# Feed-forward output product in three fp16 products instead of one fp32 product, in a fused attention, feed-forward and long-convolution kernel

## The chip, the cores and the metric

The kernel runs on the eight NeuronCores of one Trainium2 chip. A core has TensorE (PE, matmuls), VectorE (DVE), ScalarE (ACT), GpSimd (POOL) and a queue engine SyncE (SP) that here issues most of the DMAs. Each engine runs its own instruction list in order; semaphores join them. Two cores share one image of the batch of four: both compute everything up to the channel mix for the whole image, and each computes half of the output's channels. The metric is the device time of the slowest core in microseconds.

## The reference

```python
# layer 0, convolutional attention over 7x7 windows, 8 heads
x = x + L0_conv(gn(x))
# layer 1 on tokens, width 128
t = t + L1_attn(ln(t))
t = t + L1_ffn(ln(t))        # long convolution by FFT, not touched here
# L1_attn(x):
attn = quantum_attn(x, theta)              # products of cosines
x1 = layernorm(x + attn, gamma1, beta1)
q = cos(phi) * cos(x1[..., :8])            # 8 numbers a token
h = relu(einsum('bsq,fq->bsf', q, w1) + b1)      # 2048 hidden units
ffn = einsum('bsf,ef->bse', h, w2) + b2          # the product that is changed
return layernorm(x1 + ffn, gamma2, beta2)
```

All inputs and outputs are fp32.

## The kernel before, in words

The program has five stages: `prepare` (weights, masks and layouts, until about 39 us), `strips` (until about 660 us), `spectrum`, `channel_mix` and `inverse`. The diff touches `prepare` and `strips` and the class `Filters` that works inside `strips`.

`prepare` brings `w1`, `b1` and `w2` in by DMA. TensorE turns `b1` and `w2` (lines 199 and 202), ScalarE copies the turned `w2` out as fp32 `tok["w2T"]` (line 249). VectorE splits `w1` with `b1` appended into three bf16 parts and stacks them (`three_parts`, lines 318 to 322), TensorE turns the stack (line 208) and ScalarE copies it out as `tok["w1s"]` (line 252).

`strips` goes through the image in eight strips of 8 rows (512 tokens, `STOK`). It is software-pipelined over strips: step `i` runs the windowed attention of strip `i`, the middle part (`mid`: first norm, cosines, second norm) of strip `i-1`, the hidden layer of the feed-forward of strip `i-2` (`ffn`), and the last outputs and the final norms of strip `i-3` (`fin`). After the eighth strip three drain steps (`pe_drain`, `act_drain`, `dve_drain`) run what is left. Each engine has its own function for a step; the order of the work is written out by hand in ten slots `u` = 0 to 9.

In slot `u` TensorE computes the scores (line 520), turns the probabilities of slot `u-1` in two parts (line 537), computes two hidden tiles (`pe_hidden`, line 591, 54 rows by 128 columns of `w1s` against 512 tokens, bf16) into the one PSUM bank `psH`, and applies the probabilities of slot `u-2` (line 552). There are FT = 16 hidden tiles `f` of 128 units. `pe_output` (line 604) multiplies hidden tile `f` (four blocks of 128 tokens) by `w2T` in fp32 and adds up all 16 tiles in the bank `psF`; the dictionaries `OUT_EARLY` and `OUT_LATE` and `pe_project` say where: output 0 in slot 4, 1 and 2 in slot 5, 3 and 4 in slot 6, 5 in slot 7, 6 and 7 in slot 8, outputs 8 to 12 in the projection that opens the next step, and 13, 14, 15 in its slots 0, 1, 2.

ScalarE in slot `u` copies the first turned part (line 709), takes the relu of the even hidden tile from `psH` to the fp32 tile `h` (`act_relu`, line 732), copies the second turned part, takes four exponentials (line 701) and takes the relu of the odd hidden tile. The next hidden tile waits for the relu before, since both use `psH`.

VectorE in slot `u` masks the scores and takes their maximum (`dve_max`, line 804), and has the parts of `mid` and `fin` spread over the slots; in slot 2 it waits in `dve_mid3` (line 843) for the cosines. GpSimd makes the attention windows of a step, copies the strip's `t0` three times through its stages (`t0` to `t0m` to `t0g` to `t0f`, by `pool_copy`, line 431), takes the roots of the norms (`pool_root`, line 1012) and the polynomial of the cosines (`pool_cos`, lines 1017 to 1024), and chooses the core's half of the channels (`pool_choose`, lines 1029 and 1033).

`Filters` prepares the long convolution's matrices in the free slots of the first two strips; its scratch space is `h` and `late`, and its loads are issued by SP at the start of `strips`.

Of the kernel before, what the change touches and what calls it, by code (L numbers as in the profile page):

```python
# [75 lines left out]
def prepare(nc, pers, tok, x, wq, wk, wv, rel_h, rel_w, phi_ffn, theta, w1, b1, w2, b2, g1, be1, g2, be2, sel):  # L76


    with ExitStack() as ctx:
# [24 lines left out]
        w1_in = sb("tw_w1", [P, FT, NQB + 1])  # L104
        b1_in = sb("tw_b1", [FT, P])
        rest = [sb(f"tw_rest{n}", [P, FT, NQB + 1]) for n in range(2)]
        part = [sb(f"tw_part{n}", [P, FT, NQB + 1], BF16) for n in range(3)]
        stack = sb("tw_stack", [P, FT, NST, NQB + 1], BF16)
        w2_in = sb("tw_w2", [P, FT, P])
# [3 lines left out]
        psW = [ctx.enter_context(nc.psum_tensor(f"tw_ps{n}", [P, 4, P], F32)) for n in range(6)]  # L113
# [3 lines left out]
        rows_in, w1_s, w2_s = sem("tw_rows_in"), sem("tw_w1_in"), sem("tw_w2_in")  # L117
# [4 lines left out]
        stacked, turned = sem("tw_stacked"), sem("tw_turned")  # L122
# [4 lines left out]
        def _(sp):  # L127
# [4 lines left out]
            sp.dma_start(w2_in[:], w2.rearrange("e (k f) -> e k f", f=P)).then_inc(w2_s, 16)  # L132
# [47 lines left out]
        def _(pe):  # L180
# [17 lines left out]
            pe.wait_ge(w1_s, 32)  # L198
            pe.transpose(psW[4][:, 0, 0:FT], b1_in[:], pers["ident"][0:FT, 0:FT]).then_inc(turned, 1)
            pe.wait_ge(w2_s, 16)  # L200
            for k in range(FT):
                mm = pe.transpose(psW[k // 4][:, k % 4, :], w2_in[:, k, :], pers["ident"][:])
            mm.then_inc(turned, 1)
            pe.wait_ge(stacked, 1)
            for k in range(FT):
                if k == 8:
                    pe.wait_ge(by_act, 4)
                mm = pe.matmul(psW[(4 + k // 4) % 6][0:KST, k % 4, :], stack[:, k].rearrange("p n q -> p (n q)"),
                               pers["identb"][:], start=True, stop=True)
                if k % 4 == 3:  # L210
                    mm.then_inc(turned, 1)

        @block.scalar
        def _(act):
# [6 lines left out]
            act.dma_start(b1_in[:], b1.rearrange("(k p) -> k p", p=P)).then_inc(w1_s, 16)  # L221
            act.dma_start(w1_in[:, :, 0:NQB], w1.rearrange("(k p) q -> p k q", p=P)).then_inc(w1_s, 16)
# [24 lines left out]
            act.wait_ge(turned, 2)  # L247
            for n in range(4):
                act.copy(tok["w2T"][:, 4 * n:4 * n + 4, :], psW[n][:]).then_inc(by_act, 1)
            for n in range(4):  # L250
                act.wait_ge(turned, n + 3)
                act.copy(tok["w1s"][:, 512 * n:512 * n + 512].rearrange("p (k f) -> p k f", f=P),
                         psW[(4 + n) % 6][0:KST, :, :]).then_inc(by_act, 1)
            act.wait_ge(by_act, 10)

        @block.vector
        def _(v):
# [91 lines left out]
ATT_LINKS, MID_LINKS, FIN_LINKS = 4, 41, 19  # L349


def strips(nc, pers, tok, keep, spectral, yv, x, u_dram, t_dram):

    with ExitStack() as ctx:
# [251 lines left out]
        def pe_step(pe, i, att=True, mid=True, ffn=True, fin=True, more=True):  # L608
# [35 lines left out]
            if fin:  # L644
                pe_back(pe, i - 3, att)
# [1368 lines left out]
```

## Time and profile before

| what | us |
|---|---|
| median of three runs (lowest, highest) | 992.21 (991.55, 996.34) |
| the profiled execution, its time | 995.38 |
| its span from first to last instruction, slowest core (core 2) | 993.7 |
| busy: PE, DVE, ACT, POOL | 826.0, 639.5, 513.4, 501.5 |
| line 604 (the changed product), PE busy, 1024 records | 156.3 |
| line 732 (relu), ACT busy, 128 instructions | 75.6 |

The profile is that of one execution on the slowest core. A matmul in fp32 leaves two records, so 1024 records of line 604 are 512 products. The end of a matmul's record is modelled and includes the time for it to run through the array, so what a group occupies is read from the distance between the starts of groups, not from its duration. Line 604 is the costliest of PE's lines, but the shares of the whole span are averages over stages with different limits; the stages are read by windows of time.

### The profile page before, as it was taken

What the parts mean: (1) busy time and instruction counts of PE and PEld (TensorE: products, weight loads), DVE (VectorE), ACT (ScalarE), POOL (GpSimd) and SP (SyncE); (2) the same over time, 40 slices, a digit from 0 to 9 for tenths busy, and PEclk for the clock granted to TensorE, in tenths of its full rate; (3) what the DMA queues carried; (4) which work ended last, traced back from release to release, by engine and by line L of the source; (5) the groups of instructions that cost most, each with busy time, mean ns of one, the idle gap of its engine ahead of it and who ended that gap; (6) DMA issues with size and microseconds to landing.
All of it is one profiled execution on the core that took longest, in us unless ns stands there. A gap on an engine that the chain in (4) does not pass through costs nothing. (4 is left out here: it accounts for less than half of the span.)

```text
span 993.7 us, 25615 instructions; the slowest of 8 cores (982.9 to 993.7 us)
## 1 busy us (share of the span) xinstructions
PE 826.0 (83%) x10080; PEld 672.5 (68%) x10080; DVE 639.5 (64%) x2188; ACT 513.4 (52%) x1205; POOL 501.5 (50%) x631
## 2 busy tenths in 40 slices
PE   0688969999999899998999886907998998989854
PEld 0466746757878577686786654707888888888754
DVE  3447485252466663665645735434999999999982
ACT  2354344365473755637546431204777777777740
POOL 4110152243625537245273363220999999999970
PEclk9775755659999899799997877957999999999996
DMA  6252140000001001010000000016000100000002
GB/s 152 78 144 45 43 60 12 1 2 13 1 2 29 1 3 28 1 28 1 2 18 1 8 11 6 20 31 209 15 12 8 13 7 13 8 11 9 10 10 49
DMA packets 45048, 27.62 MB, mean 28 GB/s; under 512 B 31344, under 2 KB 40704, under 8 KB 44416
## 3 DMA queue, kind: packets, MB, share of 16 engines
q1 hardware_dynamic: 41936, 25.18, 11.2%
q8 instruction: 80, 1.31, 0.5%
q10 hardware_dynamic: 2992, 0.80, 0.5%
q14 instruction: 40, 0.33, 0.1%
HBM read 19.10 MB, written 4.78 MB: 24 GB/s over the span
## 5 line engine op out<-in xcount | busy, mean ns | idle before, releaser
L1814 DVE SCALAR_TENSOR_TENSOR cm_A<-cm_ring,s_V,cm_A 128x256 f32<-128x256 f32 x336 | 160.1, 476 | 0.6
L604 PE MATMUL st_psF<-k_w2T,st_h 128*128 128x128 f32 x1024 | 156.3, 304 | 0.5 <-DVE st_late L879 0.5
L1814 DVE SCALAR_TENSOR_TENSOR cm_B<-cm_ring,s_V,cm_B 128x256 f32<-128x256 f32 x320 | 152.3, 476 | 0.0
L604 PEld LDWEIGHTS st_psF<-k_w2T,st_h 128*128 128x128 f32 x1024 | 136.7, 210 | 20.9 <-issue 19.9
L804 DVE CUSTOM_DVE_ANT_0 st_Sm<-st_psS,k_mask 128x196 f32<-128x196 f32 x256 | 77.0, 356 | 93.1 <-PE st_psS L520 85.2
L709 ACT COPY st_PT<-st_psT 98x512 f32<-98x512 f32 x128 | 74.9, 585 | 111.2 <-PE st_psT L537 111.0
L1870 POOL TENSOR_TENSOR cm_PA<-cm_PA,cm_ZA 128x512 f32<-128x512 f32 x80 | 102.1, 1277 | 52.2 <-ACT cm_ZB L1751 52.2
L537 PE MATMUL st_psT<-k_ident,st_Pr 128*98 128x128 f32 x512 | 100.8, 331 | 18.9 <-ACT st_PT L709 15.4
L1663 PE MATMUL cm_ring<-s_mhl,cm_X1hi 128*128 128x128 f16 (+1 forms) x1152 | 102.6, 218 | 14.7 <-DVE cm_B L1814 13.5
L1663 PE MATMUL cm_ring<-s_mhl,cm_X0hi 128*128 128x128 f16 (+1 forms) x1152 | 102.8, 219 | 12.1 <-DVE cm_B L1814 11.3
L701 ACT ACTIVATE st_Pr<-st_Sm,st_nmax 128x196 f32<-128x196 f32 x256 | 96.3, 449 | 14.1 <-DVE st_nmax L804 14.0
L1870 POOL TENSOR_TENSOR cm_PB<-cm_PB,cm_ZB 128x512 f32<-128x512 f32 x80 | 102.5, 1281 | 0.0
L1663 PEld LDWEIGHTS cm_ring<-s_mhl,cm_X1hi 128*128 128x128 f16 x1152 | 85.9, 98 | 23.4 <-DVE cm_B L1814 22.1
L1751 ACT ACTIVATE cm_ZA<-cm_ring,s_V 128x256 f32<-128x256 f32 x160 | 76.2, 476 | 48.0 <-PE cm_ring L1663 48.0
L537 PEld LDWEIGHTS st_psT<-k_ident,st_Pr 128*98 128x98 f32 x512 | 65.0, 151 | 52.8 <-issue 39.1
L1663 PEld LDWEIGHTS cm_ring<-s_mhl,cm_X0hi 128*128 128x128 f16 x1152 | 87.2, 99 | 19.4 <-DVE cm_B L1814 18.2
L1663 PE MATMUL cm_ring<-s_mhl,cm_X0lo 128*128 128x128 f16 (+1 forms) x576 | 98.3, 219 | 0.0
L1663 PE MATMUL cm_ring<-s_mhl,cm_X1lo 128*128 128x128 f16 (+1 forms) x576 | 97.8, 218 | 0.0
L732 ACT ACTIVATE st_h<-st_psH 128x512 f32<-128x512 f32 x128 | 75.6, 591 | 36.8 <-PE st_psH L591 36.7
L552 PEld LDWEIGHTS st_psO<-st_V,st_PT 98*64 98x64 f32 x2048 | 80.5, 161 | 18.1 <-issue 15.9
L552 PE MATMUL st_psO<-st_V,st_PT 98*64 98x17 f32 x2048 | 86.9, 229 | 0.0
L1751 ACT ACTIVATE cm_ZB<-cm_ring,s_V 128x256 f32<-128x256 f32 x160 | 76.2, 476 | 0.0
(322 smaller groups left out, 1506.1 us busy)
## 6 DMA issues: line engine op xcount, KB each, us to landing
pr_x<-in_x_dram SPq DMA_DIRECT2D x4, 512.0 KB, 10.3
st_strip<-in_x_dram SPq DMA_DIRECT2D x8, 256.0 KB, 3.4
s_f<-table_f SPq DMA_DIRECT2D x1, 2048.0 KB, 9.9
st_h<-in_L_ffn_M_phi_plus_dram SPq DMA_DIRECT2D x16, 128.0 KB, 3.1
st_h<-n_L_ffn_M_phi_minus_dram SPq DMA_DIRECT2D x16, 128.0 KB, 3.3
u_dram<-st_uhl SPq DMA_DIRECT2D x64, 32.0 KB
fw_u<-u_dram SPq DMA_DIRECT2D x8, 256.0 KB, 6.8
s_f2g<-table_f SPq DMA_DIRECT2D x1, 2048.0 KB, 13.9
```

The source lines that it names most:

```text
L537: mm = pe.transpose(psT[0:HALF, (2 * n + hf) * P:(2 * n + hf + 1) * P], Pr[u % 2][:, 2 * part + n, HALF * hf:HALF * hf + HALF], pers["iden ...
L552: mm = pe.matmul(psO[64 * q:64 * q + 64, (HC + 1) * g:(HC + 1) * (g + 1)], PT[s][:, 2 * j + hf, 64 * q:64 * q + 64], V[:, 2 * (2 * r + q) ...
L604: mm = pe.matmul(psF[:, r * P:(r + 1) * P], h[:, f, r * P:(r + 1) * P], tok["w2T"][:, f, :], start=(f == 0 and r == 0), stop=(f == FT - 1) ...
L701: ins = act.activation(Pr[s][:, j, :], Sm[s][:, j, :], ACT.Exp, scale=-1.0, bias=nmax[s][:, j:j + 1])
L709: act.copy(PT[u % 2][:, 4 * part:4 * part + 4, :].rearrange("p w c -> p (w c)"), psT[0:HALF, :])\
L732: act.activation(h[:, 2 * u + n, :], psH[:], ACT.Relu).then_inc(S[("relu_even", "relu_odd")[n]], 1)
L804: ins = v.tensor_tensor_reduce(Sm[s][:, j, :], psS[j][:, 0:KEYS], pers["mask"][:], -1.0, 3.0e38, ALU.add, ALU.min, nmax[s][:, j:j + 1])
L1663: mm = pe.matmul(out[:, 2 * q + v, 0:EH * n], X[blk % 2][hx][:, q ^ r, v].rearrange("d j b -> d (j b)"), mhl[:, hm, r, k:k + n, :].rearran ...
L1751: ins = act.activation(t[:, i, :].rearrange("p (s e) -> p s e", s=4), term(ring[g % NRING][:], i), ACT.Copy, scale=V[:, v, r, blk, k + i:k ...
L1814: v.scalar_tensor_tensor(out=sums(s), in0=term(z, i), scalar=value, in1=so_far, op0=ALU.mult, op1=ALU.add).then_inc(d_summed, 1)
L1870: pool.tensor_tensor(s[:], s[:], z[:], ALU.add).then_inc(p_summed, 1)
```

## The change

The output product is made of three fp16 products: the high half of `h` with the high half of `w2`, high with low, and low with high. ScalarE takes the relu of each hidden tile twice, once to fp16 (`h[:, 0]`) and once in fp32 to one of NFULL = 3 rotating tiles; the low half is their difference (`make_low`), taken by VectorE in the slots (`LOW_AT`: tiles 2u-2 and 2u-1 in slot `u`) and by GpSimd in the drain (`pool_drain`). A relu waits for the low half three tiles before it, and each output waits for its low half. `w1` is scaled for each hidden unit by 1024 over a bound of that unit, `w2` by the bound and a common scale; the gain is taken back in `dve_fin1`. The preparation of `w1`, `b1` and `w2` moves from `prepare` to the first strip (`FeedForwardWeights`). The three copies of `t0` on GpSimd are gone: `t0` rotates over four buffers. In the drain the hidden tiles rotate over the four banks `psS`.

`FeedForwardWeights` works so: at the end of the first projection TensorE turns `w2` in sixteen fp32 transposes through `psF` and `psH` (`pe_turn`); ahead of slot 0 VectorE does eight small operations and `three_parts` on `w1`, then four multiplications of the turned `w2` by the bounds and the maximum over the result (`dve_first`); in slots 1 to 4 TensorE turns the stack of `w1` parts, four bf16 matmuls a slot, and ScalarE copies them out; in slot 4 VectorE does four operations on one column and the two halves of `w2`, 128 x 2048 each.

```diff
@@ prepare: gone from TensorE, ScalarE and VectorE
-            for k in range(FT):
-                mm = pe.transpose(psW[k // 4][:, k % 4, :], w2_in[:, k, :], pers["ident"][:])
...
-            act.wait_ge(by_act, 10)
+            act.wait_ge(by_act, 2)
...
-            three_parts(v, ch, w1_in[:], [t[:] for t in rest], [t[:] for t in part])
@@ pe_output
-            pe.wait_ge(S[("relu_even", "relu_odd")[f % 2]], 8 * k + f // 2 + 1)
+            pe.wait_ge(S["h_lo"], FT * k + f + 1)
             for r in range(NPAIR):
-                mm = pe.matmul(psF[:, r * P:(r + 1) * P], h[:, f, r * P:(r + 1) * P], tok["w2T"][:, f, :],
+                for m, (hh, hw) in enumerate(((0, 0), (0, 1), (1, 0))):
+                    mm = pe.matmul(psF[:, r * P:(r + 1) * P], h[:, hh, f, r * P:(r + 1) * P], tok["w2T"][:, hw, f, :],
@@ act_relu
+            wait(act, "h_lo", FT * k + f + 1 - NFULL)
+            full, bank = h_full[(FT * k + f) % NFULL], psS[f % 4] if drain else psH
+            wait(act, "ffn_done", FT * (k - 1) + f + 1)
-            act.activation(h[:, 2 * u + n, :], psH[:], ACT.Relu).then_inc(S[("relu_even", "relu_odd")[n]], 1)
+            act.activation(h[:, 0, f, :], bank[:], ACT.Relu).then_inc(S["h_hi"], 1)
+            act.activation(full, bank[:], ACT.Relu).then_inc(S[("relu_even", "relu_odd")[n]], 1)
@@ dve_step
+                if ffn:
+                    for f in LOW_AT[u]:
+                        make_low(v, i - 2, f)
+        def make_low(eng, k, f):
+            eng.wait_ge(S["h_hi"], FT * k + f + 1)
+            eng.wait_ge(S[("relu_even", "relu_odd")[f % 2]], 8 * k + f // 2 + 1)
+            eng.tensor_tensor(h[:, 1, f, :], h_full[(FT * k + f) % NFULL], h[:, 0, f, :], ALU.subtract).then_inc(S["h_lo"], 1)
@@ GpSimd in the drain (k: a = 5, b = 6, c_ = 7)
+            pool_mid_root(pool, roots, c_, 0)
+            pool_cos_a(pool, roots, arg[:], turns[:], c[:], 2 * c_ + 1)
+            pool_lows(pool, b, range(0, 2))
+            pool_cos_b(pool, roots, turns[:], c[:])
+            pool_lows(pool, b, range(2, 5))
+            pool_cos_c(pool, roots, turns[:], c[:])
+            pool_lows(pool, b, range(5, 11))
+            pool_mid_root(pool, roots, c_, 1)
+            pool_lows(pool, b, range(11, 14))
+            pool_phase_cos(pool, roots, c_)
+            pool_lows(pool, b, range(14, FT))
+            pool_fin_root(pool, roots, a, 0)
+            pool_lows(pool, c_, range(0, 4))
+            pool_choose(pool, a)
+            pool_lows(pool, c_, range(4, 6))
+            pool_fin_root(pool, roots, a, 1)
+            pool_lows(pool, c_, range(6, 10))
+            pool_fin_root(pool, roots, b, 0)
+            pool_lows(pool, c_, range(10, 14))
+            pool_choose(pool, b)
+            pool_lows(pool, c_, range(14, FT))
+            pool_fin_root(pool, roots, b, 1)
+            pool_fin_root(pool, roots, c_, 0)
+            pool_choose(pool, c_)
+            pool_fin_root(pool, roots, c_, 1)
@@ FeedForwardWeights, in the first strip
+        sp.dma_start(self.w1_in[:, :, 0:NQB], w1.rearrange("(k p) q -> p k q", p=P)).then_inc(self.S["w1_in"], 16)
+        sp.dma_start(self.b1_in, b1.rearrange("(k p) -> p k", p=P), allow_slow_non_contiguous=True).then_inc(self.S["w1_in"], 16)
...
@@ FeedForwardWeights.pe_turn, in its loop over the sixteen fp32 transposes
+            if n >= 2:
+                pe.wait_ge(S["w2_kept"], n - 1)
...
@@ FeedForwardWeights.dve_first, for n in range(4)
+            v.wait_ge(S["w2_turned"], n + 1)
+            v.tensor_tensor(self.w2h[:, 4 * n:4 * n + 4, :], self.banks[n % 2][:].rearrange("f (k e) -> f k e", e=P),
+                            self.bound[:, 4 * n:4 * n + 4].unsqueeze(2).to_broadcast([P, 4, P]), ALU.mult)\
...
+        v.tensor_reduce(self.mx[:, 0:1], self.w2h.rearrange("f k e -> f (k e)"), AX.X, ALU.max, apply_absolute_value=True)\
...
@@ FeedForwardWeights, VectorE in slot 4
+            v.tensor_scalar(self.tok["w2T"][:, 0], self.w2h, mx[:, 2:3], None, ALU.mult).then_inc(S["split"], 1)
+            v.scalar_tensor_tensor(out=self.tok["w2T"][:, 1], in0=self.w2h, scalar=mx[:, 2:3], in1=self.tok["w2T"][:, 0],
+                                   op0=ALU.mult, op1=ALU.subtract).then_inc(S["split"], 1)
```

## Rows read from the trace of the kernel before

**Rows 1.** Busy time by stretch, core 2: us, busy by engine (records), clock, DMA.
```profile
57.20:124.00 66.80, 58.57 (x659) 43.74 (x643) 41.35 (x174) 28.34 (x65) 7.01 (x15) 0.59 0.27 59
...
264.20:324.00 59.80, 57.48 (x712) 44.71 (x696) 37.35 (x164) 35.60 (x78) 27.41 (x44) 1.00 0.06 13
324.00:387.40 63.40, 60.23 (x712) 46.48 (x696) 37.26 (x164) 35.78 (x78) 29.87 (x45) 0.95 0.05 12
387.40:452.70 65.30, 61.78 (x712) 47.73 (x696) 37.22 (x164) 35.77 (x78) 29.88 (x45) 0.92 0.05 12
452.70:515.00 62.30, 59.06 (x712) 45.88 (x696) 37.19 (x164) 35.82 (x78) 29.87 (x45) 0.97 0.04 8
```

**Rows 2.** Timeline of PE, fourth strip: start, us, line, what [idle before].
```profile
275.15 0.59 PE L520 MATMUL st_psS<-st_K,st_Q 32*64 32x196 f32 x16
...
279.01 0.59 PE L520 MATMUL st_psS<-st_K,st_Q 32*64 32x196 f32 x16
...
289.10 0.59 PE L520 MATMUL st_psS<-st_K,st_Q 32*64 32x196 f32 x16
...
294.51 0.59 PE L520 MATMUL st_psS<-st_K,st_Q 32*64 32x196 f32 x16
...
309.79 1.14 PE L604 MATMUL st_psF<-k_w2T,st_h 128*128 128x128 f32 x8
310.77 0.98 PE L473 MATMUL st_psH<-k_xpad,k_LB 128*128 128x32 f32 x8
```

**Rows 3.** Timeline of PE in the channel mix, fp16 products of 128x128.
```profile
700.42 0.28 PE L1663 MATMUL cm_ring<-s_mhl,cm_X0hi 128*128 128x128 f16 x2
...
700.59 0.28 PE L1663 MATMUL cm_ring<-s_mhl,cm_X0hi 128*128 128x128 f16 x2
```

**Rows 4.** Timeline of ACT, slots 3 and 4 of the fourth strip.
```profile
276.35 0.59 ACT L709 COPY st_PT<-st_psT 98x512 f32<-98x512 f32 x1
276.83 0.60 ACT L732 ACTIVATE st_h<-st_psH 128x512 f32<-128x512 f32 x1
...
278.22 1.50 ACT L701 ACTIVATE st_Pr<-st_Sm,st_nmax 128x196 f32<-128x196 f32 x4
279.62 0.58 ACT L732 ACTIVATE st_h<-st_psH 128x512 f32<-128x512 f32 x1
```

**Rows 5.** Timelines of DVE and of PE, slots 2 to 4 of the fifth strip.
```profile
334.44 2.16 DVE L843 TENSOR_TENSOR st_c<-st_c 128x64 f32<-128x64 f32 x7 [2.98 <-POOL st_c L1024]
...
339.92 0.96 PE L520 MATMUL st_psS<-st_K,st_Q 32*64 32x196 f32 x16 [1.02 <-DVE st_nmax L804]
```

**Rows 6.** Timelines of DVE and of ACT at the end of prepare.
```profile
33.84 0.19 DVE L318 COPY tw_w<-tw_ps 128x16 f32<-128x16 f32 x1
...
36.20 0.28 DVE L324 TENSOR_TENSOR k_b<-k_b,k_be 128x128 f32<-128x128 f32 x1
...
37.03 2.03 ACT L252 CAST k_w1s<-tw_ps 54x512 bf16<-54x512 f32 x4 [5.56 <-PE tw_ps L208]
```

**Rows 7.** Groups of DVE by line: count, busy us, mean ns, idle before.
```profile
L905 DVE TENSOR_TENSOR st_late<-st_late 128x512 f32<-128x512 f32 x8 | 5.5, 692 | 0.3
...
L1426 DVE TENSOR_REDUCE fi_mx<-st_h 128x1 f32<-128x2304 f32 x1 | 2.6, 2553 | 0.0
```

**Rows 8.** Timelines of DVE and POOL, from the last attention output to the last `dve_fin1`.
```profile
567.98 0.29 DVE L820 TENSOR_TENSOR st_t<-st_at,st_xt 128x128 f32<-128x128 f32 x1
...
588.38 1.27 POOL L1023 TENSOR_TENSOR st_c<-st_c,st_turns 128x512 f32<-128x512 f32 x1
...
645.37 0.69 DVE L879 TENSOR_TENSOR st_late<-st_psF,st_late 128x512 f32<-128x512 f32 x1 [4.84 <-PE st_psF L604]
```

**Rows 9.** Timelines of DVE and POOL, one operation of DVE alone and beside GpSimd.
```profile
607.95 1.12 DVE L780 TENSOR_SCALAR st_late<-st_late,st_mvf,st_vf 128x128 f32<-128x128 f32 x4 [1.47 <-POOL st_vf L1012]
...
613.98 1.04 POOL L1029 TENSOR_TENSOR st_late<-st_late,k_half 128x512 f32<-128x512 f32 x1
...
614.04 2.37 DVE L780 TENSOR_SCALAR st_late<-st_late,st_mvf,st_vf 128x128 f32<-128x128 f32 x4 [1.48 <-POOL st_vf L1012]
```

More of the change, by code:

```diff
@@ L103, in prepare @@
         ph = sb("pr_ph", [P, 3, NQB])
[L104 to L109, printed above, removed]
         th = sb("tw_th", [P, NQB])
@@ L643, in pe_step @@
                     filters.pe(pe, 10 * i + u)
+                if i == 0:
+                    weights.pe(pe, u)
             if fin:
@@ L973, in dve_step @@
                     dve_out(v, ach, i, 3)
+                if i == 0:
+                    weights.dve(v, u)
                 if i < 2:
@@ new lines, in pool_choose, with pool_mid_root, pool_fin_root, pool_step @@
+            pool.tensor_tensor(half[:, :, 0, :], half[:, :, 0, :], half[:, :, 1, :], ALU.add).then_inc(S["t_chosen"], 1)
+        def pool_mid_root(pool, ch, k, n):
+            pool_root(pool, ch, "mid", mvm, vm, 2 * k + n + 1)
+        def pool_fin_root(pool, ch, k, n):
+            pool_root(pool, ch, "fin", mvf, vf, 2 * k + n + 1)
+        def pool_step(pool, roots, i, mid=True, ffn=True, fin=True, more=True):
+            pool_windows(pool, i)
+            if mid:
+                pool_mid_root(pool, roots, i - 1, 0)
+            for u in range(10):
+                if mid and u == 0:
+                    pool_cos_a(pool, roots, arg[:], turns[:], c[:], 2 * i - 1)
+                    pool_cos_b(pool, roots, turns[:], c[:])
+                    pool_cos_c(pool, roots, turns[:], c[:])
+                if mid and u == 3:
+                    pool_mid_root(pool, roots, i - 1, 1)
+                if mid and u == 5:
+                    pool_phase_cos(pool, roots, i - 1)
+                if fin and u == 5:
+                    pool_fin_root(pool, roots, i - 3, 0)
+                if fin and u == 8:
+                    pool_fin_root(pool, roots, i - 3, 1)
+            if fin:
+                pool_choose(pool, i - 3)
@@ L1078, in _ @@
             sp_load(sp, 0)
+            weights.load(sp, w1, b1)
             filters.load(sp, *spectral)
@@ L1118, in _ @@
             pool.wait_ge(S["one"], 1)
-            run(pool, lambda eng, i, **parts: pool_step(eng, roots, i, **parts), lambda eng, i, **parts: pool_step(eng, roots, i, att=False, more=False, **parts))
+            run(pool, lambda eng, i, **parts: pool_step(eng, roots, i, **parts), lambda eng, i, **parts: None)
+            pool_drain(pool, roots)
 KF = 16
```

258 lines of the change are left out of this document (169 added, 89 removed).

## The prediction, made before the changed kernel was run

> **What bounds the kernel now.** I read the list of cores first (eight spans within 1.1%, so nothing sits in one core), then the busy time by stretch, then the timelines of the engines in one strip, in the first strip and in the drain. In the channel mix nothing changes, so only prepare, the strips and the drain count.
>
> In the steady strips [rows 1] TensorE is busy for 57.5 of 59.8 us in the fourth strip; VectorE for 37.4, ScalarE for 35.6, GpSimd for 27.4. That strip runs at full clock (2.4 GHz). The next three have the same instructions and take 63.4, 65.3 and 62.3 us, with a mean granted clock of 0.95, 0.92 and 0.97, so at times at 1.2 GHz. What goes ahead of the fall is in [rows 5]: VectorE waits 2.98 us for the cosines of GpSimd, TensorE therefore waits 1.02 us for VectorE's maximum, and the scores at 339.92 are the first at half speed (0.96 us against 0.59 in [rows 2]). A slot without an output takes 3.86 us from scores to scores (275.15 to 279.01), one with two outputs 5.41 (289.10 to 294.51) [rows 2]. So TensorE bounds the slots with outputs; in the others it is coupled to ScalarE.
>
> **One output on TensorE.** Between two groups of projection one output of four fp32 products takes 0.98 us (309.79 to 310.77) [rows 2]. In the channel mix three fp16 products of the same shape, each with its own weights, start 0.17 us apart [rows 3], 0.057 us each; twelve take 0.68. An output gets 0.30 us cheaper, the 128 of them 38 us if TensorE were the limit everywhere. Below: 0.98 again (nothing saved) if the mix of stationary operands broke that pace; nothing in the rows says so.
>
> **ScalarE in a slot.** A copy takes its place for 0.48 us (276.35 to 276.83), the four exponentials for 1.40 (278.22 to 279.62) [rows 4]. A slot now has two copies, two relus and the exponentials, about 3.35 us; two relus more make 4.3. The chain of a slot is then: hidden tile 0.15 us after the last relu, two relus on it, the second copy, 1.40 of exponentials, two relus. I get 4.43 us for a slot with no output, 4.62 with one (the output delays the second turn), and for two outputs TensorE's own 5.41 less 0.60, with 0.04 of waiting, 4.85. Slots 1 to 7 have one output four times, none once, two twice: now 4 x 4.5 (my estimate, from the same chain with one relu and 0.98) + 3.86 + 2 x 5.41 = 32.7; then 4 x 4.62 + 4.43 + 2 x 4.85 = 32.6. So in the slots the gain on TensorE is eaten by ScalarE. Slot 0 and the opening relus cost 0.9 more, the last outputs in slot 8 give 0.3 back, and outputs 8 to 12 in the projection, where ScalarE has room, give 5 x 0.31 = 1.55. A strip at full clock: 0.95 us less.
>
> **VectorE in a strip.** Sixteen low halves at 0.69 us [rows 7] are 11 us, 48 of 60 busy. In slots 2 to 4 it is full: a maximum 1.2, two lows 1.4 and the mid or fin part of 4.3, 2.6 and 2.9 (the timeline of that strip) make 17.9 us against 13.7 of three slots, with some 4 us of lead. Beside GpSimd's elementwise work the same four operations took 2.37 us instead of 1.12 [rows 9], and the first lows run beside its cosines. I take 1.0 us a strip for maxima that come late, in bounds of 0 and 2.5. The three copies of t0 vanish from GpSimd, so the cosines come some 3 us earlier: the wait of 2.98 goes, and with it TensorE's 1.02 [rows 5], in four strips.
>
> **The clock in a strip.** The 3.86 us slot becomes 4.43 with 1.1 us in which TensorE waits for ScalarE, in pieces of half a microsecond, and there are 8 us between output 15 and output 0. Before, 1.02 of waiting at that place was enough [rows 5]. So I expect the clock to fall in slots 3 and 4 in every one of the five strips. Before, a fall cost on average 63.7 - 59.8 - 1.0 = 2.9 us [rows 1]. ScalarE's longer slots hide a part of slow matmuls, the outputs hold the array for less time; I take 2.8. The fourth strip: -0.95 + 1.0 + 2.8 = +2.9; the fifth to eighth: -0.95 - 1.0 + 1.0 - 0.1 = -1.05 each. The five: -1.3. The third strip has 13 cheaper outputs with the projection behind it, -3.9, and 1.4 of ScalarE in slots that were short: -2.5.
>
> **Prepare.** It ends with ScalarE's copies at 39.06. What leaves VectorE is 33.84 to 36.20 [rows 6]; then it ends at about 34.4, and nothing else is later: -4.6. Its cover (the DMA of w2, now waited for by SP) had landed before w2 was turned, ahead of these rows. If VectorE's part at 33.84 had been covered by something else, the gain would be nothing.
>
> **First strip.** (a) TensorE turns w2 in front of the xpatch turn; groups 3 and 4 wait for VectorE's multiplications: 2.6. (b) VectorE has four multiplications at 0.69 and a maximum over 2048 columns, 2.55 x 2048/2304 = 2.3 [rows 7], ahead of its first score: 1.8 beyond (a). (c) Sixteen turns of the stack at half clock (the strip's mean is 0.59 [rows 1]), twice 0.057 each: 1.8, on TensorE, which is the limit there. (d) In slot 4 VectorE has two passes over 2048 columns and small ones, 4.5 us, of which the idle time hides about half: 2.0. Together +8.2, in bounds of 3 (VectorE's parts hidden) and 11 (w1 and b1 land late: two DMAs of short rows are put in front of the filters' loads on SP's queue; the matrices they delay are used 20 us later). If nothing hides (d), 10.7.
>
> **Drain.** From the last attention output at 568.27 to the last dve_fin1 at 645.37 are 77.1 us [rows 8]. A low on GpSimd is priced by a product of two tensors, 1.27 us [rows 8], 1.3 with its gap; the bounds are 1.04 [rows 9] and 1.5. Fourteen lows stand before or in the chain that makes the last strip's hidden input: 5 inside the cosines (+6.5), 6 behind them where GpSimd had 4.3 us free (+3.5), 3 more (+0.9); the copy is gone (-1.25): +9.7. Then the outputs of the last strip, which waited for TensorE, come with the lows: these 16, two roots and two chooses take 31 us where TensorE took 38.7, and VectorE must finish the strip before: -5.8. VectorE's operations beside GpSimd's lows stretch as in [rows 9], +3.4; the choose ahead of the last root +0.6, its stretching of the last scaling gone -1.2; two lows more before the last attention output +1.4. Sum +8.1, rounded down to +7.5 as part of the stretch lies under the lows; bounds +2 and +14.
>
> In sentences by themselves: the Trainium skill, "GPSIMD Engine Reference", section 3.1, gives 4497 ns for a sum of two fp32 tensors with 2048 columns on GpSimd. A quarter of it, 1.12 us, is an estimate from that page; by it the drain would come out some 2 us shorter. The trace's 1.27 is used.
>
> **The sum.** -4.6 + 8.2 - 2.5 - 1.3 + 7.5 = +7.3. The profiled execution has a span of 993.7 and 1.7 around it, 995.4; with the change 1002.7. The median of the runs is 992.2, 3.2 below; there it is 999.5.
>
> **Rivals.**
> A, the other side: the clock stays up in the strips. The wait for the cosines, the one long gap, is gone, and the new ones are short. The fourth strip bore waits in slots 1 to 3 at full clock [rows 1]. It decides from the point where slots 3 and 4 run at full clock in all strips: five times 2.8 less, 985.5, faster. Against it: TensorE was busy in [rows 5] but for about 1 us, and fell. By the Trainium skill, "TensorE: Matmul & The Clock Gate", section "HAM oscillation", long idle gaps between bursts are what throttles; with that rule alone this rival would be the likeliest, but the fall at 339.92 came without a long gap.
> B: the falls last longer, as fp16 outputs work the array for less time, and each strip is like the longest, 65.3 [rows 1], 2.7 more than mine: +13.5, 1013.
> C: VectorE and GpSimd don't hinder each other, lows on GpSimd cost 1.04. Five strips give 1.0 each, the drain 5.5: 989, no change.
>
> **Chances.** Mine 0.43, A 0.20, B 0.13, C 0.24. About 0.5% is what a measurement tells from no change: below 987.3 faster, above 997.2 slower. Of mine two thirds lie above and a tenth below; A is faster but for a tenth; C is mostly same. Faster 0.25, same 0.30, slower 0.45. The range reaches from A's lower side, with an easier drain, to B: 980 to 1013. My own case alone: 994 to 1007.
>
> **What would show it.** Right: ACT with 4.4 to 4.8 us a slot between its exponentials; a twelve-product output of 0.68 us; a granted clock below 1.00 in the fourth strip; no wait of line 843 for the cosines; strips starting at 35 us and the second strip's projection 3 to 4 us later than before; the drain from the last attention output to the last fin1 at 82 to 86 us. Wrong: steady strips under 60 us (A), a drain no longer than 77 (C), or a PE pace for fp16 far from 0.057.

## The result and the profile after

| | before | changed |
|---|---|---|
| median of four runs, us (lowest to highest) | 991.88 (991.5 to 996.34) | 1008.25 (1006.03 to 1010.88) |
| ratio, 95% interval | | 1.0156 (1.0116 to 1.0195) |
| profiled execution, its time | 995.38 | 1006.03 |
| its span, slowest core | 993.7 (core 2) | 1004.2 (core 1) |
| its span, mean of the eight cores | 988.2 | 991.4 |

The kernel got slower by 16 us. Some executions of any of these kernels, with or without the change, are some per cent longer with the cores of one die at a lower granted clock, and the times given here are medians of the executions without that. The first thing to see is that the mean core lost only 3.2 us in the profiled execution: the time is that of the slowest core, and the cores have drifted apart. The list of cores of the changed kernel (span, mean granted clock):

```profile
core 0: 1000.8 us, clock 0.850
core 1: 1004.2 us, clock 0.841
core 2: 986.0 us, clock 0.865
core 3: 985.2 us, clock 0.873
```

In its other three runs, too, the fastest core took 983.6 to 985.9 us and the slowest 1005.5 to 1009.1. All cores execute the same instructions.

The stages, from the timelines of all cores (a strip runs from one copy of `xt` on ScalarE to the next; strips are counted from 0 here, so the "fourth strip" of the prediction is strip 3):

| stretch | mean core before | mean core after | change | slowest core (2, then 1) |
|---|---|---|---|---|
| until strip 0's `xt` copy | 56.3 | 54.0 | -2.3 | -4.8 |
| strip 0 | 65.4 | 70.4 | +5.0 | +4.5 |
| strip 1 | 75.2 | 74.3 | -0.9 | -0.2 |
| strip 2 | 65.0 | 63.8 | -1.2 | +1.5 |
| strips 3 to 6 | 251.1 | 244.7 | -6.4 | +4.3 |
| strip 7, to the last attention output | 52.6 | 49.1 | -3.5 | -6.0 |
| from there to the last `dve_fin1` | 77.0 | 90.6 | +13.6 | +13.7 |
| the rest | 345.5 | 344.5 | -1.0 | -2.4 |
| sum | | | +3.3 | +10.6 |

Two things stand out: the drain is 13.6 us longer on every core, and strips 3 to 6 are shorter on most cores and longer on some.

Steady strips first. Busy time by stretch of the changed kernel (columns as in [rows 1]), two strips of core 2, then strips 3 to 6 of core 1:

```profile
320.50:380.30 59.80, 53.39 (x760) 40.34 (x760) 47.97 (x180) 43.31 (x94) 28.25 (x42) 1.00 0.05 13
380.30:440.10 59.80, 53.39 (x760) 40.35 (x760) 48.43 (x180) 43.31 (x95) 27.65 (x42) 1.00 0.06 13
```
```profile
264.60:328.40 63.80, 58.85 (x760) 43.92 (x760) 47.26 (x180) 43.29 (x94) 26.95 (x41) 0.89 0.05 12
328.40:388.30 59.90, 53.38 (x760) 40.34 (x760) 48.12 (x180) 43.38 (x95) 28.34 (x42) 1.00 0.05 13
388.30:455.90 67.60, 63.20 (x760) 46.93 (x760) 48.81 (x180) 43.38 (x95) 27.38 (x42) 0.82 0.05 12
455.90:519.70 63.80, 58.85 (x760) 43.96 (x760) 49.33 (x180) 43.30 (x95) 28.73 (x42) 0.89 0.03 8
```

A strip at full clock takes 59.8 us, as the fourth strip did in [rows 1], although TensorE is busy 4.1 us less in it (57.5 to 53.4) and ScalarE 7.7 us more. Of 32 strips (3 to 6 on eight cores) 24 take 59.7 to 60.8 us; the other eight 63.0 to 67.7, at a mean granted clock down to 0.82. Before, all 24 of the strips 4 to 6 took 61.4 to 66.6. So a fall of TensorE's clock to half speed (1.2 GHz) is now rarer and, where it comes, mostly longer. It hits single cores, and the slowest core is the one that it hit most often.

Here is TensorE in strip 5 of core 1, at the start of the fall (the output takes 1.46 us in place of 0.84), inside it and behind it, and then the same place in strip 5 of core 2, where the clock stays up:

```profile
397.60 0.39 PE L583 MATMUL st_psH<-k_qT,k_w1s 54*128 54x512 bf16 x1 [1.02 <-ACT fi_phis L731]
397.92 1.46 PE L597 MATMUL st_psF<-k_w2T,st_h 128*128 128x128 f16 x12
...
402.54 0.96 PE L501 MATMUL st_psS<-st_K,st_Q 32*64 32x196 f32 x16
...
415.73 0.96 PE L501 MATMUL st_psS<-st_K,st_Q 32*64 32x196 f32 x16
...
423.17 0.59 PE L501 MATMUL st_psS<-st_K,st_Q 32*64 32x196 f32 x16
```
```profile
389.66 0.39 PE L583 MATMUL st_psH<-k_qT,k_w1s 54*128 54x512 bf16 x1 [1.02 <-ACT fi_phis L731]
389.98 0.84 PE L597 MATMUL st_psF<-k_w2T,st_h 128*128 128x128 f16 x12
```

The fall begins about 10 us into the strip, in slot 2, and is over by slot 6: a clock of 0.82 over 67.6 us is about 24 us at half speed. Both cores wait the same 1.02 us ahead of that place, and it is TensorE's longest wait in nearly every one of the 32 strips, with a fall or without. So the length of the wait alone doesn't decide whether the clock falls.

ScalarE in slot 3 of strip 5, core 2:

```profile
391.78 1.50 ACT L696 ACTIVATE st_Pr<-st_Sm,st_nmax 128x196 f32<-128x196 f32 x4
393.19 0.58 ACT L730 ACTIVATE st_h<-st_psH 128x512 f16<-128x512 f32 x1
393.66 0.58 ACT L731 ACTIVATE fi_phis<-st_psH 128x512 f32<-128x512 f32 x1
394.14 0.58 ACT L704 COPY st_PT<-st_psT 98x512 f32<-98x512 f32 x1
394.73 0.60 ACT L730 ACTIVATE st_h<-st_psH 128x512 f16<-128x512 f32 x1
395.22 0.59 ACT L731 ACTIVATE fi_phis<-st_psH 128x512 f32<-128x512 f32 x1
395.70 0.59 ACT L704 COPY st_PT<-st_psT 98x512 f32<-98x512 f32 x1
396.16 1.52 ACT L696 ACTIVATE st_Pr<-st_Sm,st_nmax 128x196 f32<-128x196 f32 x4
```

Behind the exponentials the starts follow each other at 0.46 to 0.59 us with nothing between: ScalarE is full, and a slot without output takes 4.38 us (396.16 - 391.78). TensorE makes an output of twelve fp16 matmuls in 0.68 us (389.98 to 390.66 on the timeline, 0.98 before in [rows 2]).

The drain. Timeline of VectorE, core 2, and the group of GpSimd's lows (one a line: count, busy us, mean ns):

```profile
568.09 1.43 DVE L886 COPY st_late<-st_early 128x512 f32<-128x512 f32 x1
577.47 7.22 DVE L844 TENSOR_TENSOR st_early<-st_early 128x64 f32<-128x64 f32 x7 [7.95 <-POOL st_early L1046]
...
588.32 3.65 DVE L781 TENSOR_SCALAR st_early<-st_early,st_mvm,st_vm 128x128 f32<-128x128 f32 x4 [1.47 <-POOL st_vm L1026]
...
598.01 1.06 DVE L866 TENSOR_TENSOR st_fq<-st_fq,k_cosphi 128x32 f32<-128x32 f32 x1 [3.60 <-POOL st_fq L1046]
599.10 1.07 DVE L309 CAST st_qpart<-st_fq 128x32 bf16<-128x32 f32 x1
...
617.21 4.51 DVE L781 TENSOR_SCALAR st_late<-st_late,st_mvf,st_vf 128x128 f32<-128x128 f32 x4 [6.62 <-POOL st_vf L1026]
...
627.03 4.52 DVE L781 TENSOR_SCALAR st_late<-st_late,st_mvf,st_vf 128x128 f32<-128x128 f32 x4 [1.47 <-POOL st_vf L1026]
```
```profile
L1020 POOL TENSOR_TENSOR st_h<-fi_phis,st_h 128x512 f16<-128x512 f32 x32 | 36.9, 1177 | 2.5 <-ACT fi_phis L731 2.4
```

Seven multiplications of 64 columns that take 2.16 us by themselves (L843 in [rows 5]) take 7.22: six of the seven end 0.13 us after a low half of GpSimd (1.15 us) has ended, the seventh, with no low beside it, takes 0.27. The four of L781 take 3.65 and 4.5 instead of 1.12 [rows 9], and two of 32 columns 1.06 and 1.07 instead of 0.19.

### The profile page after: what moved, and what is told of

The parts are those of the page before. It is cut to its first block and busy times, and to the rows that moved or that the text cites. A ratio compares the mean times of both kernels' runs of the same rounds, so it can differ in the third digit from the quotient of the medians.

```text
span 1004.2 us, 27032 instructions; the slowest of 8 cores (984.9 to 1004.2 us)
## 1 busy us (share of the span) xinstructions
PE 807.1 (80%) x10594; PEld 646.2 (64%) x10594; DVE 728.8 (73%) x2301; ACT 572.9 (57%) x1329; POOL 520.6 (52%) x639
## 5 line engine op out<-in xcount | busy, mean ns | idle before, releaser
L597 PE MATMUL st_psF<-k_w2T,st_h 128*128 128x128 f16 x1536 | 121.8, 240 | 3.1 <-DVE st_late L880 2.1
L597 PEld LDWEIGHTS st_psF<-k_w2T,st_h 128*128 128x128 f16 x1536 | 104.4, 110 | 25.7 <-issue 20.5
L518 PE MATMUL st_psT<-k_ident,st_Pr 128*98 128x128 f32 x512 | 103.9, 339 | 21.2 <-ACT st_PT L704 18.5
L704 ACT COPY st_PT<-st_psT 98x512 f32<-98x512 f32 x128 | 75.1, 587 | 74.6 <-PE st_psT L518 72.7
L1838 PE MATMUL cm_ring<-s_mhl,cm_X1hi 128*128 128x128 f16 (+1 forms) x1152 | 102.7, 218 | 14.9 <-DVE cm_B L1989 13.7
L533 PEld LDWEIGHTS st_psO<-st_V,st_PT 98*64 98x64 f32 x2048 | 84.7, 168 | 18.6 <-issue 16.8
L533 PE MATMUL st_psO<-st_V,st_PT 98*64 98x17 f32 x2048 | 91.1, 233 | 0.0
L1025 POOL TENSOR_SCALAR st_vm<-st_mvm 128x4 f32<-128x4 f32 x16 | 3.7, 232 | 149.9 <-DVE st_mvm L774 149.9
```

The costliest lines, as they stand in the source:

```text
L518: mm = pe.transpose(psT[0:HALF, (2 * n + hf) * P:(2 * n + hf + 1) * P], Pr[u % 2][:, 2 * part + n, HALF * hf:HALF * hf + HALF], pers["iden ...
L533: mm = pe.matmul(psO[64 * q:64 * q + 64, (HC + 1) * g:(HC + 1) * (g + 1)], PT[s][:, 2 * j + hf, 64 * q:64 * q + 64], V[:, 2 * (2 * r + q) ...
L597: mm = pe.matmul(psF[:, r * P:(r + 1) * P], h[:, hh, f, r * P:(r + 1) * P], tok["w2T"][:, hw, f, :], start=(f == 0 and r == 0 and m == 0), ...
L704: act.copy(PT[u % 2][:, 4 * part:4 * part + 4, :].rearrange("p w c -> p (w c)"), psT[0:HALF, :])\
L1025: ch.link(pool.tensor_scalar(vv[:, 0], mv[:, :, 1], 1e-5, None, ALU.add))
L1838: mm = pe.matmul(out[:, 2 * q + v, 0:EH * n], X[blk % 2][hx][:, q ^ r, v].rearrange("d j b -> d (j b)"), mhl[:, hm, r, k:k + n, :].rearran ...
```

## The experiments

"Mean core" is the mean of the eight spans in the profiled execution.

### The drain: strip 6's low halves on VectorE

The edit, abridged:

```diff
 def dve_drain:
+                for f in range(0, 4): make_low(v, i - 2, f)
             dve_fin1(v, i - 3)
...
+                for f in range(4, 11): make_low(v, i - 2, f)
                 mid3, mid4
+                for f in range(11, 13): make_low(v, i - 2, f)
                 mid4c, mid5, keep_x1
+                for f in range(13, FT): make_low(v, i - 2, f)
 def pool_drain:
-            pool_lows(pool, b, ...)    # all five
```

> The changed kernel with the sixteen low halves of strip 6 taken by VectorE in the drain (four ahead of fin1, seven while it waits for the cosines, two behind the statistics, three ahead of mid6) instead of GpSimd; those of strip 7 stay on GpSimd. Theory (GpSimd's lows stretch VectorE's small operations, L844 x7 from 2.15 to 7.2 us, L781 x4 from 1.12 to 3.65): L844 x7 back at 2.15, the cosines 5.7 us earlier, from the last attention output to the last fin1 80 us instead of 90.6, time 998. If VectorE's lows beside the cosines run unhindered at 0.69 us: 77. Rival (the drain is long since TensorE runs it at half clock): the stretch stays over 86 us, time above 1004.

Measured: the stretch from the last attention output to the last `dve_fin1` is 79.1 us on the mean core, the mean core 977.0 instead of 991.4. VectorE in that kernel's drain, core 3:

```profile
559.61 4.82 DVE L1032 TENSOR_TENSOR st_h<-fi_phis,st_h 128x512 f16<-128x512 f32 x4
...
565.58 7.26 DVE L1032 TENSOR_TENSOR st_h<-fi_phis,st_h 128x512 f16<-128x512 f32 x7
575.82 2.15 DVE L844 TENSOR_TENSOR st_early<-st_early 128x64 f32<-128x64 f32 x7 [2.98 <-POOL st_early L1058]
...
582.24 1.12 DVE L781 TENSOR_SCALAR st_early<-st_early,st_mvm,st_vm 128x128 f32<-128x128 f32 x4 [0.93 <-POOL st_vm L1038]
```

L844 is back at 2.15, L781 at 1.12. The lows take 1.04 to 1.2 us each beside the cosines instead of 0.69, so they fill VectorE's wait and no more. The median is 995.6 us (ratio to before 1.000, 0.997 to 1.003): in the profiled execution seven cores took 972 to 978 and one, with long strips, 993.5.

### The drain: the low halves nearly left out

`pool_lows` takes one column instead of 512.

> The changed kernel with the low halves of the drain (strips 6 and 7) taken over one column instead of 512, so that the work of GpSimd there is left out. Theory: the stretch from the last attention output to the last fin1 falls from 90.6 to 75.6 by the four terms 5.65 (cosines), 5.1, 2.5 and 1.75 (VectorE beside the lows), and to about 71 as the last strip's outputs then follow ScalarE. Rival (only the lows that stand inside the cosines count): 85. Rival (half clock): 86 or more.

Measured: 66.5 us for the stretch, where 71 stood in the theory; the mean core 969.2, and the time 985.3 us (two runs, ratio 0.9914, 0.9887 to 0.9941). From the last attention output to strip 7's stacked inputs it takes 36.6 us (50.8 in the changed kernel, 37.0 before), from there to the last `dve_fin1` 29.9 (39.8, and 40.0 before). The mean granted clock over the stretch is 0.76 (core 4), against 0.71 in the changed kernel: TensorE runs at half clock for about half of it here too, with 24 us less, so the rival of the half clock falls. The kernel with one product below speaks against it as well: TensorE's clock over its drain is 0.52 and the stretch as long as in the changed kernel.

### The clock: spare work for TensorE

```diff
+        def pe_spare(pe, i, u):
+            if u >= 4:
+                return
+            if u < 2:
+                wait(pe, "out_read", 4 * i)
+            for _ in range(6):
+                pe.matmul(psO[:, 512 - 256:512], tok["w2T"][:, 0, 0, :], tok["w2T"][:, 1, 0:2, :].rearrange("f k e -> f (k e)"), start=True, stop=True)
...
+                if att and u % 2 == 1 and i >= 3:
+                    pe_spare(pe, i, u)
```

> The changed kernel with six spare fp16 matmuls (128 rows by 256 columns, constants, into unused columns of the bank psO) in each of slots 0 to 3 of strips 3 to 7: 0.64 us of TensorE a slot, where it waited about 1.1 us a slot for ScalarE. Theory (in the steady strips the clock falls because the array has too little work in slots 0 to 3, and stays low until the projection at the strip's end): strips 3 to 6 run at full clock on all cores, at 59.8 to 61 us each and none at 64 or 67; the mean core gains about 4 us, the slowest core some 15, near 992. Rival (the falls are the chip's answer to too much work, or come at random): as many falls as before or more, time 1008 or above.

Measured: all 32 strips 3 to 6 take 60.7 to 60.8 us, and none has a fall. Core 0, two of them:

```profile
327.60:388.40 60.80, 56.30 (x792) 42.39 (x799) 47.03 (x180) 43.34 (x94) 27.74 (x42) 1.00 0.06 13
388.40:449.10 60.70, 56.20 (x792) 42.29 (x792) 47.45 (x180) 43.23 (x94) 27.00 (x42) 1.00 0.05 13
```

The mean core stays as it was (991.6; each strip pays 1.0 us for the spare work), but the cores are within 986.7 and 995.7, and the median falls from 1008.3 to 996.9 (ratio to before 1.0034, 1.0018 to 1.0050). The spare matmuls, and no other change, took the falls away. They do two things at once: they are more work for the array, and they fill waits. TensorE's idle time in a strip goes from 6.4 us (59.80 less 53.39) to 4.5 (60.80 less 56.30), its longest wait from 1.02 to 0.83. This experiment can't tell the two apart. Nor did the theory have the end of a fall right: as shown above it is over by slot 6, long before the projection.

### The clock: two products left out

The kernel with spare work, with the high by high product alone: four matmuls an output instead of twelve.

> The same kernel with spare matmuls, with the high by high product alone: 4 matmuls an output instead of 12, 7.3 us of TensorE a strip left out, ScalarE and VectorE as they are. Read: strips 4 to 6 at full clock. Theory (TensorE is the limit in the projection, 5 outputs of 0.45 us, and in a part of the slots with two outputs): 57.5 to 58.5. Rival (TensorE is the limit nowhere in the slots): 60.3 in a strip with the projection's part hidden as well. Rival (TensorE everywhere): 53.5.

Measured: the slowest of all, 1024.2 us (one run), with a mean core of 1018.2. Core 4, strip 4:

```profile
331.80:401.40 69.60, 63.98 (x664) 44.15 (x663) 47.62 (x180) 43.30 (x94) 30.36 (x43) 0.75 0.04 11
```

and core 6, strip 6, the only one of 32 at full clock throughout:

```profile
466.10:523.50 57.40, 49.74 (x656) 35.37 (x656) 48.04 (x180) 42.87 (x95) 26.49 (x40) 1.00 0.04 9
```

The full-clock strip is where the theory had it: 7.3 us of TensorE's work less give 3.4 us (60.8 to 57.4), so TensorE is the limit for about half of its own saving. But the run as a whole was expected by none of the theories: in 31 of 32 strips the clock fell, most of them got longer, up to 69.7 us at a clock of 0.75, and less work made the slowest kernel. It is a single run, but it is slow only where outputs are made: strips 0 and 1 take 70.4 and 74.6 us on the mean core (70.5 and 75.0 with twelve matmuls), all that follows the last `dve_fin1` 344.8 (344.9), while strips 2 to 6 take 330.7 instead of 308.3. Here too two things change at once, as waits come where the matmuls were: in core 6's strip the longest is 1.17 us and TensorE idles for 7.7.

### The rotation of t0 alone, in the kernel before

The three `pool_copy` lines are gone; `t0[i % 4]` is written by `dve_out` and read by `mid1`, `fin3`, `pool_choose` and `pe_back`, as in the changed kernel. Nothing else of the change.

> The kernel before with one part of the change alone: t0 rotates over four buffers and GpSimd's three copies are gone. Theory (the wait of VectorE for the cosines let TensorE idle 1 us in slot 3, and that is what dropped the clock in strips 4 to 7): the wait of L843 falls from 2.98 to under 0.5 us, the strips 4 to 6 take 59 to 60 us instead of 62.3 to 66.6 and the drain 1.3 less, time 980 to 984. Rival (the falls have another cause): strips at 62 to 65 us still, time 989 to 992.

Measured: 976.65 us, ratio 0.9827 (0.9801 to 0.9854), below the theory's 980 to 984. The wait for the cosines is gone, and a steady strip runs at full clock (core 2: VectorE, then a strip):

```profile
330.24 2.15 DVE L845 TENSOR_TENSOR st_c<-st_c 128x64 f32<-128x64 f32 x7
```
```profile
315.90:375.70 59.80, 57.49 (x698) 44.69 (x697) 37.32 (x164) 35.62 (x77) 26.74 (x42) 1.00 0.06 15
```

Strips 3 to 6 take 59.8 us but for two of 32 (69.6 each, strip 6 of cores 1 and 3, whose spans of 975.1 and 974.1 set the time). Core 1's, and TensorE's longest wait in it, with the first output at half speed (1.70 us in place of 1.16):

```profile
441.80:511.30 69.50, 67.55 (x696) 51.43 (x696) 37.29 (x164) 35.70 (x78) 26.65 (x42) 0.83 0.03 7
```
```profile
450.11 0.39 PE L593 MATMUL st_psH<-k_qT,k_w1s 54*128 54x512 bf16 x1 [0.54 <-ACT st_h L734]
450.43 1.70 PE L606 MATMUL st_psF<-k_w2T,st_h 128*128 128x128 f32 x8
```

So a fall can begin with no wait above 0.54 us in its strip, and the 30 strips without one have the same wait. The drain is 2.5 us shorter (74.5 for 77.0), and strip 7 before it 6.1 (46.5 for 52.6). The rotation alone gains 9.3 us in strips 3 to 6. The changed kernel, which contains it, gains 6.4 there.

### Spare work in the kernel before, and with the rotation

> The kernel before with three spare bf16 matmuls (128 rows by 256 columns, constants, into unused columns of psO) in slots 1, 2 and 3 of strips 3 to 7, 0.32 us of TensorE a slot. Theory (too little work of the array beside the wait for the cosines drops the clock): strips 4 to 6 at full clock, 60 to 61 us instead of 62.3 to 66.6, time 984 to 987 against 992 to 994. Rival (the wait itself, not the amount of work, sets it): strips as before plus 1 us, 994 to 998.

> The kernel before with the rotation of t0, and two spare matmuls of 256 columns in slots 0 to 2 of strips 3 to 7 (0.21 us a slot). With the rotation alone two of eight cores had one strip of 69.6 us and set the time. Theory: no strip over 61 us on any core, each of the five 0.3 to 0.6 us longer, slowest core 970 to 974, time 972 to 976 (even with or a little under 976.7). Rival (the long strip isn't one of the clock, or the spare work is too little): one strip of 69 us again on some core, 978 to 980.

Measured, in the kernel before: strips 4 to 6 at 61.0 to 61.1 us on all cores but one (62.1), though VectorE's wait for the cosines is still there (core 2):

```profile
333.30 2.16 DVE L857 TENSOR_TENSOR st_c<-st_c 128x64 f32<-128x64 f32 x7 [2.52 <-POOL st_c L1038]
```

The time is 988.6 us, ratio 0.9946 (0.9914 to 0.9978), somewhat above the expected 984 to 987. The profiled execution is the fastest of them, 981.8 us with a mean core of 978.1 in place of 988.2; what lengthens the others, up to 990.4, no trace shows. VectorE's wait as such does not set the fall. TensorE's does not come through, however: its longest in these strips is 0.54 us, as the spare matmuls fill the 1.02 of [rows 5]. So this run, too, leaves open whether the work or the filled wait keeps the clock up. With the rotation: all strips 60.2 to 60.3, spans 967.4 to 971.8, and 974.0 us, ratio 0.9818 (0.9787 to 0.9850): what the rare long strip cost is what the spare work costs. This and the rotation alone are the two fastest of the kernels that leave out no part of the result, and not told apart.

### Both repairs in the changed kernel

> The changed kernel with both repairs: strip 6's low halves on VectorE in the drain, and the six spare matmuls in slots 0 to 3. Theory (the two are independent): drain as with VectorE alone (78.6 us from the last attention output to the last fin1), strips at 60.8 on all cores; mean core 977, slowest 980 to 982, time 983. Rival (the rotation's gain is still in there and the three products bring nothing): above 977 in any case, so worse than the rotation alone.

Measured: strips at 60.7 to 60.8 (one of 62.1), the drain at 79.1; mean core 979.5, slowest 982.7, time 983.5 (ratio 0.9905, 0.9879 to 0.9932). The two add up as expected. It is 1% faster than before, and 0.8% slower than the rotation alone (0.9905 / 0.9827). The rival's condition, above 977, holds too; it doesn't exclude the theory.

### ScalarE and VectorE in the strips

> The changed kernel with ScalarE's second relu (fp32) over 64 of 512 columns from the second strip of the feed-forward on, so that most of the fp32 tile is left out. Theory (ScalarE's second relu eats TensorE's gain in the slots): a slot without output goes from about 4.4 back to 3.9 us and strips without a fall of the clock take 55 to 57 us instead of 59.8. Rival (VectorE, with sixteen low halves, bounds the strips): 59 us or more still.

> The kernel with spare matmuls in slots 0 to 3 (whose steady strips all take 60.8 us at full clock), with ScalarE's fp32 relu over 64 of 512 columns from the second strip of the feed-forward on. Read: the length of strips 4 to 6. Theory (ScalarE is the limit of about half of a strip's slots, VectorE of slots 3 and 4): 58.8, the 2.0 us that the short relu gave without spare work. Rival (ScalarE everywhere): 56. Rival (not ScalarE): 60.5.

> The same kernel with spare matmuls, with the low halves over one column of 512 from the second strip of the feed-forward on, in the drain as well, so that 10 us a strip of VectorE are left out. Read: strips 4 to 6. Theory (VectorE full in slots 2 to 4 costs about 1 us a strip, the forecast's term): 59.8. Rival (VectorE hinders in no slot): 60.8. Rival (VectorE is the strip's limit): 57 to 58.

Measured. Short fp32 relu: the one strip without a fall (strip 3 on six cores) takes 57.7 to 57.8 us instead of 59.7, above the 55 to 57 of the theory; in strips 4 to 6 the clock falls on every core (61.8 to 66.0), and the time is 1003.7 in place of 1008. That makes 26 of 32 strips with a fall, against 11 of 32 in the changed kernel (three of these short ones), though TensorE has the same matmuls and waits less: in strip 3 its longest wait is 0.66 us in place of 1.02. Read with spare work, where the clock holds up to strip 5:

```profile
384.00:443.40 59.40, 56.05 (x784) 42.35 (x784) 48.66 (x180) 37.67 (x95) 27.83 (x42) 1.00 0.05 13
```

That is core 1, strip 5; strips 3 to 5 take 58.7, 59.4 and 59.4 in place of 60.8. In strip 6 the clock fell on five of the eight cores (63.4 to 66.3), with the very spare matmuls that kept it up in all 32 strips above; core 0, strip 6:

```profile
437.60:503.80 66.20, 63.26 (x784) 47.39 (x784) 49.05 (x180) 37.56 (x94) 28.71 (x42) 0.87 0.03 8
```

The time is 989.3 us (one run). Low halves of one column, strip 5 of core 1:

```profile
382.90:443.40 60.50, 56.23 (x784) 42.36 (x784) 39.98 (x180) 43.14 (x94) 26.17 (x41) 1.00 0.05 13
```

7.5 us less of VectorE's work gives 0.3 us. So ScalarE's second relu costs 1.4 to 2.1 us a strip at full clock and VectorE's lows 0.3: in the first kernel the theory's 58.8 holds for strip 3 and is 0.6 short for the next two, and in the second the rival by which VectorE hinders in no slot is nearer than my term of 1.0. In the drain of the second kernel the lows are short as well, and its time is 973.3 (one run).

### The first strip: VectorE's maximum over w2

```diff
-        v.tensor_reduce(self.mx[:, 0:1], self.w2h.rearrange("f k e -> f (k e)"), AX.X, ALU.max, ...)
+        v.tensor_reduce(self.mx[:, 0:1], self.w2h[:, 0, :], AX.X, ALU.max, ...)
```

> The changed kernel with the maximum over w2 taken over 128 instead of 2048 columns (it stands on VectorE between w2's multiplications and the first slot's masked scores; 2.3 us shorter). Read: the mean over the cores of the xt copy of strip 1 (first copy plus length of strip 0), 124.4 us in the changed kernel. Theory (VectorE is late ahead of slot 0, TensorE waited 3.26 us for it): 122.3. Rival (hidden by ScalarE or by the half clock of that strip): 124 or more.

Measured: strip 1's `xt` copy at 120.5 us, 3.9 earlier instead of 2.1. TensorE's wait for slot 0's maximum, core 2, in the changed kernel and in this one:

```profile
57.14 0.60 PE L501 MATMUL st_psS<-st_K,st_Q 32*64 32x196 f32 x16 [3.26 <-DVE st_nmax L805]
```
```profile
56.43 0.60 PE L501 MATMUL st_psS<-st_K,st_Q 32*64 32x196 f32 x16 [1.38 <-DVE st_nmax L805]
```

1.9 us of it are the wait. The other 2 come later in the strip, with the clock: strip 0's granted clock is 0.62 to 0.66 on the eight cores here and 0.59 to 0.61 in the changed kernel. Why it rises earlier the run doesn't show. Later strips still fall on four cores, and the time is 1004.8 us (one run).

## Why the prediction was right or wrong

The direction was right and the time, 999.5, too low by 8.75. It lies in the range of 980 to 1013, and just outside that of my own case (994 to 1007).

**Prepare and first strip: right.** +3.6 was the sum of the two, +2.7 was measured on the mean core: the first `xt` copy came 2.3 us earlier, where -4.6 and (a) make -2.0, and strip 0 took 5.0 more, where (b), (c) and (d) make 5.6. Of (b), forecast at 1.8, 1.9 is shown above as TensorE's wait; (c) and (d) were not tested one by one. The third strip gave 1.2, not 2.5.

**A slot on ScalarE: right but for the slot with two outputs.** Forecast and measured: 4.43 and 4.38 us without an output, 4.62 and 4.72 with one (396.16 to 400.88), 4.85 and 5.23 for the first with two outputs (400.88 to 406.11, 0.48 of it ScalarE's wait for VectorE's maximum). "In the slots the gain on TensorE is eaten by ScalarE" is borne out: about half of TensorE's saving counted in the kernel with one product; by that share, an estimate, the 16 outputs by 0.30 us give 2.4 of their 4.8, and the second relu costs 1.4 to 2.1 of these. The full-clock strip of -0.95 + 1.0 came out at 59.8 as the one before. The 1.0 for VectorE was mis-sized (0.3), and hence the 0.95 as well (its own terms add up to 1.0).

**The clock: the step that failed.** "I expect the clock to fall in slots 3 and 4 in every one of the five strips", at 2.8 us a fall. In three strips of four (3 to 6) it fell hardly or not at all, which was rival A; in the fourth strip, where a clock below 1.00 was named as a sign of being right, it fell on one core of eight (0.89, core 1 above). Where it did fall, the strip took 3 to 8 us more, which was the price of rival B. On the mean core strips 3 to 7 lost 9.9 us where I had 1.3. On the slowest core they lost 1.7, which is my number by cancellation alone, not by its reason. What I had not seen is that the two go together and that the time is a maximum over eight cores: few but long falls leave the mean alone and move the slowest core.

What makes the clock fall stays open. Shown is that spare matmuls take the falls away in three kernels but for single strips of 62 us, and that leaving out two products of three brings them nearly everywhere; both change the array's work and TensorE's waits at once. The longest wait alone is not the rule: 1.02 us stood ahead of strips with and without a fall, and the rotation alone fell with 0.54. The amount of matmuls alone isn't either: with the short relu the same matmuls, closer together, fell in 26 strips of 32 instead of 11, and with the spare ones in 5 instead of none. So B's reason, that fp16 outputs work the array for less time, fits the kernel with one product and is not shown by it; A's, that the cosines' wait goes, is shown by the rotation alone, in 30 strips of 32.

By the Trainium skill, "TensorE: Matmul & The Clock Gate", section "HAM oscillation", it is long idle gaps between bursts that throttle. The falls here came without one: with waits of 0.50 and 1.02 us before them in the changed kernel (core 1 at 397.60), and with 0.54 in the rotation alone. Here the measurement decides.

**The drain: mis-sized.** +7.5 was forecast and +13.6 measured, within the bound of 14. The part up to strip 7's stacked inputs had +9.7 for the lows and +3.4 for VectorE beside them, 13.1, and took 13.8; but the split was wrong. The lows inside the cosines cost 4.3 net of the copy; those behind them cost GpSimd nothing, and VectorE 5.1 (L844), 2.5 (L781) and 1.8 (L866, L309). The term that failed is the next, -5.8 for the outputs of the last strip that "come with the lows": measured, 40.0 us became 39.8. GpSimd's own work there is as short as I had it, but it waits for VectorE, whose L781 takes 4.5 us beside the lows (4.00 and 2.34 us of GpSimd's idle time end on VectorE), so the hindrance probably counts twice; no run separates the two. The kernel with short lows shows what the lows cost there in all: 29.9 us in place of 39.8.

By the Trainium skill, "SBUF — State Buffer", section "SBUF: two separate sides", VectorE and GpSimd share one pair of ports, which goes to one of them for the whole of an instruction; VectorE needs it when it reads two inputs from SBUF or runs in a mode with two ports. The trace agrees for the multiplications, which have two inputs: they end with a low half, 1.03 us for 64 columns. L781 and the cast of L309 have one tensor input and were held up likewise; in which mode they ran the traces don't say.

**The sum by parts.** The rotation is worth 1.7% (0.9827) and the whole change costs 1.6% (1.0156), so the rest, the three products with what feeds them, costs 3.3% (1.0156 / 0.9827), some 32 us. On the mean core it is 22.0: 16.1 in the drain, 2.5 up to strip 1's copy, 2.9 in strips 3 to 6, 2.6 in strip 7, and -2.1 elsewhere.

Open: what decides on which core and in which strip a fall begins. Cores with the same instructions differ, but not at random: core 1's sequence of 63.8, 59.8, 67.6 and 63.8 us in strips 3 to 6 comes again on core 0 in the kernel with the short maximum and on core 6 in the one with short lows. And it can be seen before the steady strips begin. Strip 2 took 66.2 us on core 1 and 63.5 on the other seven. In the kernel with the short maximum the four cores with 66.2 or 68.9 us in strip 2 have spans of 1001.3 to 1003.1, the four with 63.5 have 978.4 to 984.8. It isn't the only way in: core 0 of the changed kernel had 63.5 there and took 1000.8 in all.

## What to carry to other kernels

Where eight cores run the same program, read the length of each stage on every core and ask for the slowest one: a rare event of 3 to 8 us a core hardly shows in the mean, and sets the time. A faster TensorE stage beside a full ScalarE gains little, and can lose the clock; try the parts of a change one by one, since here the by-product (three copies gone) was worth more than the change. Work moved to GpSimd is to be priced by what VectorE does beside it, operation by operation: a short one costs as much as the long one that it waits for.

## What the runs showed of the hardware

- TensorE's granted clock fell to half in 31 of 32 strips with 4 instead of 12 matmuls an output (strips up to 69.7 us at 0.75), and stayed at full speed in 32 of 32 with 0.64 us of spare matmuls a slot, which also filled a part of the waits (longest 0.83 instead of 1.02 us). With the same spare matmuls and a shorter relu it fell in 5 of 32.
- A fall can begin with no wait of TensorE above 0.54 us in its strip (rotation alone, core 1), and the same wait of 1.02 us stands in strips with and without a fall (changed kernel, cores 1 and 2).
- VectorE's and GpSimd's operations hinder each other both ways. Beside GpSimd's lows VectorE's 64 columns took 1.03 us instead of 0.31; beside VectorE's lows GpSimd's products of the cosines took 1.57 and 1.30 us in place of 1.27, and its additions of a constant 2.05 and 1.8 in place of 1.50:

```profile
562.30 1.57 POOL L1045 TENSOR_TENSOR st_early<-st_early 128x512 f32<-128x512 f32 x1
563.97 2.05 POOL L1046 TENSOR_SCALAR st_early<-st_early 128x512 f32<-128x512 f32 x1
```
- A low half, a subtraction with an fp16 output, took GpSimd 1.15 us where the fp32 product took 1.27 [rows 8].
